# A graph attention layer: the per-head loops of VectorE and ScalarE written out as straight programs

### What does this kernel compute?

```python
seq = (x @ W_seq).reshape(N, H, DH)              # N 4096, H 16, DH 64
score1 = jnp.einsum('nhd,d->hn', seq, a1)
score2 = jnp.einsum('nhd,d->hn', seq, a2)
scores = score1[:, :, None] + score2[:, None, :]
scores = jax.nn.leaky_relu(scores, negative_slope=0.2)
scores = scores + (1.0 - adj)[None, :, :] * -65500.0
attn = jax.nn.softmax(scores, axis=-1)
hidden = jnp.einsum('hij,jhd->ihd', attn, seq).reshape(N, D_IN)
hidden = jax.nn.elu(hidden @ W_out + b_out)
return layernorm(x + hidden)
```

### Which lines change?

VectorE's and ScalarE's loops over heads become Python loops over all 64 groups, so that their programs have no branch in attention, and group, head, row and buffer numbers are constants in every address and every wait. `step`, `pairs`, `evacuate`, `chunk` and `combine` issue the same operations in the same order. ScalarE's waits in `pairs` lose the wrapper `wait_alone`, which put the wait ahead of a semaphore increment of its own. The programs of TensorE, SyncE and GpSimd are the same.

```diff
@@ ScalarE
                     if q >= RING:
-                        wait_alone(act, "act", s.neg_used, (NQ - 3) * g + released(q - RING))
-                    elif not (isinstance(g, int) and g == 0):
+                        act.wait_ge(s.neg_used, (NQ - 3) * g + released(q - RING))
+                    elif g > 0:
                         was = q - RING + NQ
                         if was < NQ - 2:
-                            wait_alone(act, "act", s.neg_used, (NQ - 3) * (g - 1) + released(was))
+                            act.wait_ge(s.neg_used, (NQ - 3) * (g - 1) + released(was))
                         else:
-                            wait_alone(act, "act", s.bank_ready, 2 * g)
+                            act.wait_ge(s.bank_ready, 2 * g)
...
-            with act.Fori(0, H - 1) as hd:
-                for b in range(1, NB + 1):
-                    g, n = hd * NB + b, b + 1
-                    head, part = hd + b // NB, b % NB
-                    pairs(g, head, b % 2, late)
-                    pairs(g + 1, hd + n // NB, n % 2, early)
-                    evacuate(g)
-            for g in range(G - NB + 1, G):
-                pairs(g, H - 1, g % 2, late)
-                if g + 1 < G:
-                    pairs(g + 1, H - 1, (g + 1) % 2, early)
+            for g in range(1, G):
+                n = g + 1
+                pairs(g, g // NB, g % 2, late)
+                if n < G:
+                    pairs(n, n // NB, n % 2, early)
                 evacuate(g)
@@ VectorE
-            step(0, 0, 0, 0, (0, 1, 1), None, (NB, 1, 0, 1))
-            with dve.Fori(0, H - 2) as hd:
-                for b in range(1, NB + 1):
-                    g, n, m = hd * NB + b, b + 1, b - 1
-                    par = (hd + b // NB + 1) % 2
-                    step(g, hd + b // NB, b % NB, b % 2, (hd + n // NB, n % NB, n % 2),
-                         (g - 1, hd, m), (g + NB, hd + b // NB + 1, b % NB, par))
-            for g in range(G - 2 * NB + 1, G):
-                head, b = g // NB, g % NB
-                nxt = g + 1
-                step(g, head, b, g % 2, (nxt // NB, nxt % NB, nxt % 2) if nxt < G else None,
-                     (g - 1, (g - 1) // NB, (g - 1) % NB),
-                     (g + NB, head + 1, b, (head + 1) % 2) if head + 1 < H else None)
+            for g in range(G):
+                n, m, c = g + 1, g - 1, g + NB
+                step(g, g // NB, g % NB, g % 2,
+                     (n // NB, n % NB, n % 2) if n < G else None,
+                     (m, m // NB, m % NB) if g > 0 else None,
+                     (c, c // NB, c % NB, c // NB % 2) if c < G else None)
```

More of the change, by code:

```diff
@@ L504, in evacuate @@
             def evacuate(g):
-                if not isinstance(g, int) or g > 0:
+                if g > 0:
                     act.wait_ge(s.hout_made, g)
@@ L776, in chunk @@
                         dve.wait_ge(s.v_step, at + 5)
-                    elif not (isinstance(c, int) and c < NB + 2):
+                    elif c >= NB + 2:
                         dve.wait_ge(s.hid_stored, 2 * (c - NB - 1) * DMA)
```

### Where does the old version spend its time?

The page is one execution under the profiler, slowest core; times in us unless marked ns, Lnnn a source line. Parts: engine busy times, 40 slices in busy tenths (PEclk is TensorE's granted clock), DMA queues, the critical chain, the costliest instruction groups (busy, mean ns, idle before and its releaser), DMA issues.

```text
span 2755.0 us, 94788 instructions
## 1 busy us (share of the span) xinstructions
PE 2640.7 (96%) x37132; PEld 2263.7 (82%) x37132; DVE 2421.9 (88%) x4504; ACT 2113.9 (77%) x2030; POOL 133.0 (5%) x149
## 2 busy tenths in 40 slices
PE   7999997999999999999999999999999999899998
PEld 3555554999999999999999999999999999844443
DVE  6787778999999999899999999999999999756666
ACT  5666666798989989898998989999998999612222
POOL 1422001200000000000000000000000000000000
PEclk9999998999999999999999999999999999999999
DMA  8776664111211111121111111111112111255554
GB/s 227 187 193 174 157 151 109 28 33 34 44 32 37 35 40 36 32 44 31 37 36 39 36 32 44 32 36 43 32 36 40 36 31 35 82 144 158 147 152 129
DMA packets 319616, 205.28 MB, mean 75 GB/s; under 512 B 280848, under 2 KB 281360, under 8 KB 315280
## 3 DMA queue, kind: packets, MB, share of 16 engines
q1 hardware_dynamic: 298512, 127.21, 19.4%
q0 software_dynamic: 7040, 41.95, 7.6%
q10 hardware_dynamic: 13824, 33.56, 3.1%
HBM read 164.13 MB, written 55.31 MB: 80 GB/s over the span
## 4 chain that ended last, share of the span: by engine, by line
PE 63%; issue 20%; DVE 11%; ACT 2%; DMA 1%; SPq 1%; DVEq 1%; POOL 0%; ACTq 0%; POOLq 0%
PE ps L973 54%; PE ps L907 2%; PE ps L909 2%; PE ps L908 2%; DVE state L690 2%; ACT state L485 2%; DVE state L703 2%; DVE neg L718 1%; DVE prod L588 1%; DMA a_row<-in_L_gnn_a 1%; DVE xT_lo L572 1%; PE ps L920 1%; SPq L311 0%; DVE row L591 0%; DVE s L591 0%
## 5 line engine op out<-in xcount | busy, mean ns | idle before, releaser
L485 ACT ACTIVATE state<-s1row,s 128x1024 int8<-128x1024 f32 x1536 | 1614.9, 1137 | 69.1 <-PE ps L973 42.5
L973 PE MATMUL ps<-rhs,state 128*128 128x130 f16 x16384 | 1228.0, 220 | 48.7 <-DVE neg L718 48.7
L973 PE MATMUL ps<-rhs,neg 128*128 128x130 f16 x16384 | 1229.0, 220 | 4.4 <-DVE neg L718 4.1
L973 PEld LDWEIGHTS ps<-rhs,state 128*128 128x128 fp8e4 x16384 | 1009.5, 98 | 51.6 <-issue 51.4
L973 PEld LDWEIGHTS ps<-rhs,neg 128*128 128x128 fp8e4 x16384 | 1009.6, 98 | 6.6 <-issue 6.2
L703 DVE SCALAR_TENSOR_TENSOR state<-state,adjT 128x512 uint32<-128x512 uint32 x1024 | 705.0, 689 | 35.4 <-ACT state L485 25.5
L718 DVE TENSOR_SCALAR neg<-state 128x1024 uint16<-128x1024 uint16 x1024 | 427.4, 423 | 0.0
L690 DVE TENSOR_SCALAR state<-s1row,s 128x1024 uint8<-128x1024 f32 x512 | 384.0, 750 | 44.4 <-issue 44.4
L510 ACT ACTIVATE ev<-ps 128x1040 f32<-128x1040 f32 x128 | 132.8, 1038 | 118.0 <-PE ps L973 118.0
L907 PE MATMUL ps<-w_hi,xT_hi 128*128 128x512 f16 x512 | 195.1, 381 | 17.2 <-DVE xT_lo L572 15.2
L907 PE MATMUL ps<-o_w,hT_hi 128*128 128x512 f16 x512 | 195.0, 381 | 11.7 <-DMA hT_lo<-hid_d 11.7
(11 more groups left out here) (91 smaller groups left out, 1723.3 us busy)
## 6 DMA issues: line engine op xcount, KB each, us to landing
adj_in<-in_adj POOLq DMA_DIRECT2D x32, 1024.0 KB, 9.6
s1row<-s_d SPq DMA_DIRECT2D x63, 512.0 KB, 4.2
xin<-in_x SPq DMA_DIRECT2D x32, 512.0 KB, 9.6
seq_d<-seq_o ACTq DMA_DIRECT2D x64, 256.0 KB, 4.5
hid_d<-vbuf SPq DMA_DIRECT2D x128, 128.0 KB, 2.4
xres<-in_x SPq DMA_DIRECT2D x32, 512.0 KB, 5.1
out<-ybuf ACTq DMA_DIRECT2D x32, 512.0 KB, 5.2
stage<-seq_d SPq DMA_DIRECT2D x60, 256.0 KB, 2.9
```

What stands on the lines that cost most here:

```text
L485: nc.scalar.activation(state[:, slot, jj, :].bitcast(I8), s1row[:, slot_row, :], ACT.Sign, scale=-1.0, bias=ns2[:, head, j:j + 1]).then_in ...
L973: return nc.tensor.matmul(ps[:, k, br * V2:(br + 1) * V2], m[:, sl, jj, k * P:(k + 1) * P].bitcast(F8), rhs[:, par, j, br, :], start=start ...
```

### How fast was the old version?

| | us |
|---|---|
| median of three runs (lowest to highest) | 2758.37 (2757.96 to 2758.4) |
| the profiled execution | 2756.75 |
| its span | 2755.0 |
| PE busy | 2640.7 (96%) |
| DVE (VectorE) busy | 2421.9 (88%) |
| ACT (ScalarE) busy | 2113.9 (77%) |

### Did it help?

The edit saved 1.7% of the run time.

| | us |
|---|---|
| before, median of four runs | 2758.16 (2751.39 to 2758.4) |
| after, median of four runs | 2708.24 (2706.42 to 2710.59) |
| ratio, 95% interval | 0.9825 (0.9811 to 0.9838) |
| the profiled execution after, span | 2706.51, 2704.8 |

A forecast was written before the change was run, and what follows sets the result against it. The prediction took TensorE to bound the loop, with VectorE close behind. About 35 us of waits and 8 us of lower clock, together 43 us off 2758.4, gave 2715 us, range 2700 to 2738 us.

The forecast's parts named there:

- TensorE bounds the loop and VectorE has hardly any slack: Loop, 600 to 2160 us: per group of 29.98 us, TensorE is busy 29.32 us and VectorE 28.72 us.
- About 35 of 39 us of waits go: TensorE's waits, nearly all one per loop pass: about 35 of 39 us vanish; 13.5 us at attention's start stays.
- 8 of some 15 us of lower clock come back: Loop's granted clock, 0.99 against 1.00, costs some 15 us over 52 groups; 8 us returns if dips follow gaps.
- ScalarE's stalls lie beside TensorE's and count for nothing: ScalarE's 26.5 us in 14 stalls put down to issue lie beside TensorE's and are not counted.
- a stretch without stalls: Last seven groups, already straight: TensorE busy for 178.5 of 180 us, given as grounds that the stalls would go.
- The way to be slower, a long program that is not fetched in time: Straight program: 48 more waits of 2.4 us, one stall per group, about 2870 us; slower by over 0.2%: 0.07.

### Why was the prediction right, and which terms were mis-sized?

**Main cause.** VectorE and ScalarE looped over the heads, four groups (of 512 matmuls each) in a pass. The jump back at the end of a pass held VectorE for about 3.4 us and ScalarE for about 1.9 us, and some 25 us later TensorE ran dry. Without the jumps TensorE was busy for all of the 1560 us from 600 to 2160 us. Before, it had been idle for 34.1 us of them, and its matmuls had taken 57.27 ns instead of 56.72, which is 14.7 us more. The sum of 48.8 us is the gain but for 1 us: 2758.16 to 2708.24 us, 49.9 us off. With eight groups in a pass instead of four, six jumps instead of 13 and all run-time values kept, the kernel took 2730.91 us, so the cost goes by the jumps. With 13 pauses of 3.34 us added on VectorE to the straight program it took 2750.54 us, so a delay of that length alone costs 42.3 of the 49.9 us, with the lower clock back in it.

**The forecast of 2715 us, range 2700 to 2738,** held; the time came out 6.8 us lower.

**TensorE bounds the loop and VectorE has hardly any slack.** Right. After the change TensorE needs 29.04 us a group and VectorE is busy for 28.73 of them. A pause of 3.34 us on VectorE became a gap of 2.4 us on TensorE.

**About 35 of 39 us of waits go.** Right: TensorE's waits for the second mask fell by 34.4 us, from 52.8 to 18.4, and the 13.4 us at the start stayed.

**8 of some 15 us of lower clock come back.** Mis-sized: all 14.7 us of slower matmuls came back, and this is most of the 6.8 us. Nor was all of it the clock, as the forecast took it. Before, TensorE had such gaps at 13 places between 600 and 2160 us. Of the stretches of 20 us around them five show a granted clock of 0.91, one 0.83 and seven 1.00; three of them (PE busy and matmuls, clock, DMA share, GB/s):

```profile
660.00:680.00 20.00, 17.29 (x275) 0.91 0.16 39
1020.00:1040.00 20.00, 17.59 (x308) 1.00 0.17 39
1140.00:1160.00 20.00, 17.14 (x252) 0.83 0.16 39
```

With the pauses a stretch at 0.91 held 26 matmuls less than one at 1.00, or 1.5 us. With the stretch at 0.83 counted as two, the falls of the kernel before come to about 10 us; this is an estimate from those counts. The other 4 us or so are not explained in full: when VectorE alone was written out, the gaps were at most 1.6 us and no stretch of 20 us around a gap showed less than 1.00, and still the matmuls took 56.79 ns, or 1.9 us more over 27,149. After the change the granted clock was at 1.00 from 600 to 2160 us; when the pauses put 13 gaps of 2.4 us back, it fell after six of them.

**ScalarE's stalls lie beside TensorE's and count for nothing.** This step failed as it was put. They were hidden behind VectorE's longer ones. With VectorE alone written out the kernel took 2731.18 us: ScalarE's stalls of about 1.8 us made VectorE wait for comparisons, and TensorE ran dry 13 times, 18.2 us in all. With ScalarE alone written out it took 2754.6 us. The sum of the forecast stood because the change removes both; for VectorE's half alone its 2715 us would have been some 16 us too low. The trace of the kernel before shows it once. In its last seven groups VectorE is already straight, but ScalarE jumps back once more, at 2195 us (ScalarE, VectorE and TensorE: start, us, idle before):

```profile
2198.34 8.43 ACT L485 ACTIVATE state<-s1row,s 128x1024 int8<-128x1024 f32 x8 [1.92 <-issue]
```
```profile
2200.56 0.69 DVE L703 SCALAR_TENSOR_TENSOR state<-state,adjT 128x512 uint32<-128x512 uint32 x1 [2.23 <-ACT state L485]
```
```profile
2222.24 0.39 PE L973 MATMUL ps<-rhs,state 128*128 128x130 f16 x4 [1.49 <-DVE neg L718]
```

These 1.49 us are all that TensorE was idle in the 180 us from 2200 us, which the forecast had read as a stretch without stalls.

**The way to be slower, a long program that is not fetched in time,** did not come: neither engine shows a wait put down to issue after the change, from 440 to 2400 us.

**What fills the 3.4 us** is not isolated by a run. The trace of the kernel before has the taken branch of 63 ns and its target's first instruction 3.4 us after it. Between 600 and 2160 us the queue named q14, of kind instruction, moved, in packets, MB and share, before:

```profile
q14 instruction: 143, 1.17, 0.3%
```

and after the change:

```profile
q14 instruction: 48, 0.39, 0.1%
```

With VectorE alone written out it moved 100 packets, with ScalarE alone 96, so the loops load more code than the straight programs that do the same work. The packets also fall where the stalls are. In the kernel before, one starts in each of VectorE's 13 stalls, 1.6 to 2.6 us after the branch. With VectorE alone written out, one starts 0.9 to 1.2 us after each of ScalarE's 13 branches in this stretch, and none in the 2.7 us after its last branch at 2289.9 us, which is not taken. The packets in the 2.7 us after one of the 13 branches, at 1230.25 us, and then in VectorE's stall of the kernel before at 993.66 us:

```profile
q14 instruction: 1, 0.01, 1.0%
```
```profile
q14 instruction: 1, 0.01, 0.6%
```

"Runtime: NRT & Kernel Launch" of the Trainium skill, section Instruction fetch mechanics, says that code is fetched ahead in sequence and that a taken branch whose target lies outside the window at hand waits for a fetch. The trace agrees with both halves: the straight programs run without a stall, and the jumps of VectorE and ScalarE stall, for 3.4 and 1.9 us. That the stall is a wait for such a packet is a reading of when the packets start; no run changes the fetch alone.

### What carries over to other kernels?

Look for idle time put down to issue in front of the first instruction of a loop's body, and price it on the engine that bounds the stage, often tens of microseconds later, when the buffers between have run dry. Where two engines jump close together in a pass, one stall hides behind the other: here VectorE's loop written out alone gave 26.5 us, ScalarE's alone 3.1 us, and both together 49.9 us. Do both, or make the passes longer, which cut the cost in proportion here: six jumps instead of 13 took 26.8 us off. Price a gap on TensorE with the slower matmuls that can follow it; here they were worth 14.7 us beside 34.1 us of gaps, about 10 of them by the lower clock.

### What had not been expected of the hardware

Gaps of the same length on TensorE had two outcomes. With 13 pauses of 3.34 us added on VectorE to the straight program, TensorE had 13 waits of about 2.4 us. They were alike, and stretches of 20 us around them ran 285 matmuls at a granted clock of 0.91 or 311 at 1.00: a fall of the clock costs 26 matmuls, or 1.5 us.

Not every jump costs. In the kernel after, TensorE still loops over the groups; its branch (line 980) was executed 54 times between 600 and 2160 us (count, ns, first and last start):

```profile
L980 PEldq COMPARE_BRANCH  x54: 76/210/225, 607.0 to 2146.4; - x54
```

and TensorE was busy for all of that stretch.
